# Scores ahead of values, norms for two batches, and first weights loaded one stage ahead

### What does this kernel compute?

```python
x = x + softmax_attention(layernorm(x), ctx, ctx)          # 16 heads of 16, causal
x = x + moe0(layernorm(x))   # 8 experts, 256 -> 684 -> 256; top 2 by distance to centroids
# linear attention: no softmax, so q (k^T v) with one 16x16 product per head
q, k, v = layernorm(x) @ Wq + bq, ctx @ Wk + bk, ctx @ Wv + bv
x = x + ((q @ k.T / 4) @ v) @ Wo + bo
x = x + moe1(layernorm(x))   # 16 experts, 256 -> 128 -> 256; top 4 by softmax logits
                             # + one shared expert
```

### Which lines change?

- Softmax stage: on TensorE, `scores(t + 1, 0)` is issued before `values(t, 0)` and no longer after it.
- First experts: the weight buffer lives from the first stage on, and the first two tiles' weights are loaded at the end of the softmax stage, behind the table that names their experts.
- The linear stage's small weights and the shared expert's weights are loaded during the first experts (step 4), into buffers that live through the program.
- Linear stage: norms for two batches at a time instead of four, so that all later operations come fewer steps behind (projection at step t - 6 for t - 8, copies of rows t - 14 for t - 20, scatter t - 16 for t - 21). The bias is no longer added by GpSimd. TensorE adds it to the projection as one more product of 128x256, ones by the bias divided by 128. The order on each engine changes too: ScalarE copies the rows after `copy_o` and no longer before it, and VectorE does `place` first in its step. There are four buffers of copies instead of three.

```diff
@@ softmax stage, sync and tensor @@
+        sp.wait_ge(tables_ready, 1)
+        for tile in range(2):
+            e = sp.value_load(W.table.expert[tile:tile + 1, 0:1], min_val=0, max_val=E0 - 1)
+            sp.dma_start(W.streamed[:, tile, :], D.gate_up0[bass.ds(e, 1), :, :].squeeze(0)).then_inc(W.early, 16)
...
+            if 0 <= t + 1 < B:
+                scores(t + 1, 0)
             if 0 <= t < B:
                 values(t, 0)
-            if 0 <= t + 1 < B:
-                scores(t + 1, 0)
@@ first_experts, sync @@
-        load_weights(0)
         load_rows(sp, 0)
-        load_weights(1)
         sp.dma_start(bias_2[:, :, :].rearrange("p e d -> p (e d)"), D.bias_20.partition_broadcast(P)).then_inc(bias_in, 16)
         load_rows(sp, 2)
         for t in range(NT):
+            if t == 4:
+                for dst, src in ((K.wkv, D.wkv), (K.wq, D.wq), (K.wo, D.wo), (K.gate_t, D.gate_t), (K.shared_up, D.shared_up)):
+                    sp.dma_start(dst[:, :, :], src).then_inc(K.small_loaded, 16)
...
@@ linear_attention_and_routing @@
-    YIN, XTWO, KVS, XS, XC, KVR = 3, 10, 3, 10, 3, 2
+    NB, NR = 2, 4
+    YIN, XTWO, KVS, XS, XC, KVR = 3, 8, 3, 9, 4, 2
...
-        def add_bias(b):
-            pool.wait_ge(x2_ready, b + 1)
-            wait(pool, x3_ready, b - 1)
-            pool.tensor_tensor(x2_biased[:, b % 2, :], x2[:, b % XTWO, :], bias_o[:, :], ALU.add).then_inc(biased, 1)
+        pool.tensor_scalar(K.bias_share[:, :], bias_o[:, :], 1.0 / P, None, ALU.mult).then_inc(biased, 1)
@@ gpsimd loop @@
-            if 0 <= t - 7 < B:
-                add_bias(t - 7)
-            if 0 <= t - 20 < B:
-                stamp(t - 20)
-            if 0 <= t - 21 < B:
-                scatter(t - 21)
+            if 0 <= t - 14 < B:
+                stamp(t - 14)
+            if 0 <= t - 16 < B:
+                scatter(t - 16)
@@ scalar loop, after the change @@
+            if t >= 2 and t % NB == 0 and t // NB - 1 < B // NB:
+                root(ln3, t // NB - 1, var3_ready, rooted3)
+            if 0 <= t - 4 < B:
+                copy_xn_t(t - 4)
+            if 0 <= t - 3 < B:
+                normalise_in(t - 3)
+            if t >= 8 and t % NB == 0 and t // NB - 4 < B // NB:
+                root(ln4, t // NB - 4, var4_ready, rooted4)
+            if 0 <= t - 4 < B:
+                copy_q(t - 4)
+            if 0 <= t - 10 < B:
+                copy_xs_t(t - 10)
+            if 0 <= t - 9 < B:
+                normalise_out(t - 9)
             if 0 <= t - 5 < B:
-                normalise_in(t - 5)
...
+                copy_o(t - 5)
             if 0 <= t - 14 < B:
-                copy_xs_t(t - 14)
-            if 0 <= t - 20 < B:
-                copy_rows(t - 20)
...
+                copy_rows(t - 14)
@@ vector @@
-            dve.tensor_tensor(x3[:, b, :], out_ps[:, :], x2_biased[:, b % 2, :], ALU.add).then_inc(x3_ready, 1)
+            dve.tensor_tensor(x3[:, b, :], out_ps[:, :], x2[:, b % XTWO, :], ALU.add).then_inc(x3_ready, 1)
...
+            if (t - 16) % MB == 0 and 0 <= (t - 16) // MB < MACROS:
+                place((t - 16) // MB)
+            if t >= 2 and t % NB == 0 and t // NB - 1 < B // NB:
+                sharpen(ln3, t // NB - 1, rooted3, xn_ready, norm3_ready)
+            if 0 <= t - 6 < B:
+                add_attention(t - 6)
@@ tensor @@
         def project(b):
+            wait(pe, x3_ready, b)
+            pe.matmul(out_ps[:, :], K.ones[:, :], K.bias_share[:, :], start=True, stop=False)
             pe.wait_ge(o_copied, b + 1)
-            wait(pe, x3_ready, b)
             for k in range(CH):
-                last = pe.matmul(out_ps[:, :], o_t[:, b % 2, k, :], wo[:, k, :], start=(k == 0), stop=(k == CH - 1))
+                last = pe.matmul(out_ps[:, :], o_t[:, b % 2, k, :], wo[:, k, :], start=False, stop=(k == CH - 1))
```

More of the change, by code:

```diff
@@ L191, in attention_and_routing @@
     x_got, ctx_got = [sem(f"x_got{k}") for k in range(3)], [sem(f"ctx_got{k}") for k in range(2)]
+    tables_ready = sem("tables_ready")
     res_got, row_put, table_step = [sem(f"res_got{k}") for k in range(2)], sem("row_put"), sem("table_step")
@@ L551, in _ @@
         dve.tensor_copy(pad_i[:, :], run0[:, :]).then_inc(run_ready, 1)
-        tile_tables(dve, K, W.table, run0[:, :], table_step)
+        tile_tables(dve, K, W.table, run0[:, :], table_step).then_inc(tables_ready, 1)
     @block.tensor
@@ L706, in tile_tables @@
     chain.link(dve.tensor_copy(table.rows_in[:, :], rows[:, :]))
-    chain.link(dve.tensor_scalar(table.expert[:, :], expert[:, :], float(experts - 1), None, ALU.min))
+    return dve.tensor_scalar(table.expert[:, :], expert[:, :], float(experts - 1), None, ALU.min)
 def first_experts(nc, ctx, D, K, W):
@@ L725, in first_experts @@
     bias_2 = sb("bias_2", [P, E0, DIM])
-    w_gu = sb("w_gu", [P, WB, GU0_WIDTH])
+    w_gu = W.streamed
     QUAD = 32
@@ L771, in _ @@
         for t in range(NT):
+            if t == 4:
+                for dst, src in ((K.wkv, D.wkv), (K.wq, D.wq), (K.wo, D.wo), (K.gate_t, D.gate_t), (K.shared_up, D.shared_up)):
+                    sp.dma_start(dst[:, :, :], src).then_inc(K.small_loaded, 16)
+                sp.dma_start(K.bias_q[:, :], D.bias_q).then_inc(K.small_loaded, 16)
+                sp.dma_start(K.bias_kv[:, :], D.bias_kv.partition_broadcast(P)).then_inc(K.small_loaded, 16)
+                sp.dma_start(K.bias_o[:, :], D.bias_o.partition_broadcast(P)).then_inc(K.small_loaded, 16)
+                sp.dma_start(K.shared_down[:, :], D.shared_down).then_inc(K.small_loaded, 16)
             if t + 3 < NT:
@@ L881, in _ @@
             pe.wait_ge(rows_t_copied, t + 1)
-            pe.wait_ge(weights_in[t % WB], 16 * (t // WB) + 16)
+            if t < 2:
+                pe.wait_ge(W.early, 32)
+            else:
+                pe.wait_ge(weights_in[t % WB], 16 * (t // WB) + (16 if t % WB == 2 else 0))
             wait(pe, gated, t)
@@ L925, in linear_attention_and_routing @@
     for ln, tag in ((ln3, "ln3"), (ln4, "ln4")):
-        ln.stat, ln.mv = sb(tag + "_stat", [P, 2, 6]), sb(tag + "_mv", [P, 2, MB, 2])
-        ln.v, ln.log, ln.r, ln.sq, ln.scale, ln.shift = (sb(f"{tag}_{n}", [P, 2, MB]) for n in ("v", "log", "r", "sq", "scale", "shift"))
+        ln.stat, ln.mv = sb(tag + "_stat", [P, 2, 6]), sb(tag + "_mv", [P, NR, NB, 2])
+        ln.v, ln.log, ln.r, ln.sq, ln.scale, ln.shift = (sb(f"{tag}_{n}", [P, NR, NB]) for n in ("v", "log", "r", "sq", "scale", "shift"))
     logits, top_val, top_idx = sb("logits", [P, MB, E1]), sb("top_val", [P, MB, 8]), sb("top_idx", [P, MB, 8], U32)
@@ L950, in linear_attention_and_routing @@
         sem(n) for n in ("lg_done", "lg_read", "gap_ready", "top_exped", "picked_ready", "px_done", "px_read", "slots_ready", "copied", "stamped", "logged"))
-    LAST = B + 22
+    LAST = B + 17
     block = ctx.enter_context(nc.Block(no_gpsimd_drain=True))
@@ L972, in _ @@
         load_y(0)
[L973 to L977, removed]
         load_y(1)
@@ L985, in _ @@
                 load_y(t + 3)
-            if 2 <= t - 1 < B:
-                load_ctx(t - 1)
+            if 2 <= t + 1 < B:
+                load_ctx(t + 1)
             if t >= B:
@@ L1031, in _ @@
         nc.scalar.preload_act_table_set("natural_log_exp_and_others")
-        act.wait_ge(weights_in, 16 * 7)
+        act.wait_ge(K.small_loaded, 16 * 9)
         logs = 0
@@ L1038, in root @@
             act.wait_ge(ready, m + 1)
-            act.activation(ln.log[:, m % 2, :], ln.v[:, m % 2, :], ACT.Ln).then_inc(logged, 1)
+            act.activation(ln.log[:, m % NR, :], ln.v[:, m % NR, :], ACT.Ln).then_inc(logged, 1)
             act.wait_ge(logged, logs)
-            act.activation(ln.r[:, m % 2, :], ln.log[:, m % 2, :], ACT.Exp, scale=-0.5).then_inc(done, 1)
+            act.activation(ln.r[:, m % NR, :], ln.log[:, m % NR, :], ACT.Exp, scale=-0.5).then_inc(done, 1)
         def normalise_in(b):
-            m, j = b // MB, b % MB
+            m, j = b // NB, b % NB
             act.wait_ge(norm3_ready, m + 1)
             wait(act, xn_t_done, b - 1)
-            act.activation(xn[:, b % 2, :], x2[:, b % XTWO, :], ACT.Identity, bias=ln3.shift[:, m % 2, j:j + 1],
-                           scale=ln3.scale[:, m % 2, j:j + 1]).then_inc(xn_ready, 1)
+            act.activation(xn[:, b % 2, :], x2[:, b % XTWO, :], ACT.Identity, bias=ln3.shift[:, m % NR, j:j + 1],
+                           scale=ln3.scale[:, m % NR, j:j + 1]).then_inc(xn_ready, 1)
         def copy_xn_t(b):
@@ L1071, in normalise_out @@
             wait(act, copied, b - XS + 1)
-            act.activation(xs[:, b % XS, :], x3[:, b, :], ACT.Identity, bias=ln4.shift[:, m % 2, j:j + 1],
-                           scale=ln4.scale[:, m % 2, j:j + 1]).then_inc(xs_ready, 1)
+            act.activation(xs[:, b % XS, :], x3[:, b, :], ACT.Identity, bias=ln4.shift[:, m % NR, j:j + 1],
+                           scale=ln4.scale[:, m % NR, j:j + 1]).then_inc(xs_ready, 1)
         def copy_xs_t(b):
```

(90 more changed lines are left out.)

14 lines of the change are left out of this document (4 added, 10 removed).

### What does the profiler show before the change?

One profiled execution on the slowest core, in us unless ns is written; L12 is line 12 of the kernel. 1 busy time (PEld: TensorE's weight loads), 2 busy tenths in 40 slices (PEclk: granted clock), 3 DMA queues, 4 the chain that ended last, 5 costly groups with the idle time before them and its releaser, 6 DMA issues. The chain is left out here.

```text
span 1597.9 us, 33826 instructions
## 1 busy us (share of the span) xinstructions
PE 1315.1 (82%) x8964; PEld 1068.9 (67%) x8995; DVE 756.8 (47%) x2640; ACT 646.3 (40%) x1973; POOL 625.3 (39%) x836
## 2 busy tenths in 40 slices
PE   6888888842999999999999949877761299999967
PEld 2444444432999999999999926655551188888755
DVE  5557777650333333333333346755442055555558
ACT  5777777721222222222222214444453133333345
POOL 3335666661111111111111101155667455555568
PEclk9999999955999999999999979989975599999989
DMA  4222333226777777777777463344223445455478
GB/s 121 73 74 86 101 103 95 89 86 185 246 226 237 221 224 234 224 220 239 223 221 238 137 214 114 94 124 127 83 77 119 126 151 156 154 159 153 135 271 281
DMA packets 203958, 257.27 MB, mean 161 GB/s; under 512 B 108560, under 2 KB 172176, under 8 KB 194128
## 3 DMA queue, kind: packets, MB, share of 16 engines
q1 hardware_dynamic: 182608, 200.06, 41.6%
q0 software_dynamic: 19488, 53.34, 9.2%
q10 hardware_dynamic: 1680, 1.71, 0.5%
HBM read 197.50 MB, written 63.56 MB: 163 GB/s over the span
## 5 line engine op out<-in xcount | busy, mean ns | idle before, releaser
L789 POOL DMA_INDIRECT y_dram<-e_y,e_index x71 | 69.4, 977 | 452.0 <-DVE e_y L834 438.7
L876 PE MATMUL e_y_ps<-down_sb,e_hidden 128*128 x852 | 195.5, 379 | 0.0
L811 ACT ACTIVATE e_gate<-e_gate_ps,e_w_gu 128x128 f32<-128x128 f32 x284 | 81.2, 368 | 265.5 <-PE e_gate_ps L867 258.3
L1370 POOL DMA_INDIRECT y_dram<-e_y,e_index x143 | 138.3, 967 | 122.6 <-DVE e_index L1399 113.4
L867 PE MATMUL e_gate_ps<-e_rows_t,e_w_gu 128*128 128x128 f32 x1136 | 139.9, 277 | 39.3 <-DVE e_rows_t L839 39.3
L827 DVE SCALAR_TENSOR_TENSOR e_hidden<-e_up_ps,e_w_gu,e_gate 128x128 f32<-128x128 f32 x284 | 79.9, 344 | 192.2 <-PE e_up_ps L867 192.2
L876 PEld LDWEIGHTS e_y_ps<-down_sb,e_hidden 128*128 128x128 f32 x852 | 156.4, 190 | 18.4
L867 PEld LDWEIGHTS e_gate_ps<-e_rows_t,e_w_gu 128*128 128x128 f32 x1136 | 139.3, 194 | 42.9 <-issue 39.4
L1016 POOL DMA_INDIRECT rows_dram<-l_copies,l_slot_i x128 | 126.9, 991 | 82.3 <-issue 45.4
L1444 PE MATMUL e_gu_ps<-gate_up_sb,e_rows_t 128*128 x572 | 155.6, 395 | 1.0 <-issue 0.4
L332 ACT ACTIVATE probs_sb<-s_ps,row_neg_sb 128x128 f32<-128x128 f32 x512 | 149.8, 408 | 3.3 <-DVE row_neg_sb L409 3.2
(11 more groups left out here) (197 smaller groups left out, 2397.8 us busy)
## 6 DMA issues: line engine op xcount, KB each, us to landing
e_w_gu<-gate_up SPq DMA_DIRECT2D x71, 1393.5 KB, 6.3
e_rows<-rows_dram SPq DMA_DIRECT2D x143, 128.5 KB, 2.1
c_y_in<-y_dram SPq DMA_DIRECT2D x32, 512.0 KB, 5.2
e_rows<-rows_dram SPq DMA_DIRECT2D x560, 16.0 KB
l_y_in<-y_dram SPq DMA_DIRECT2D x32, 256.0 KB
down_sb<-down SPq DMA_DIRECT2D x32, 192.0 KB
x_in_sb<-x SPq DMA_DIRECT2D x32, 128.0 KB
ctx_t_sb<-ctx_t SPq DMA_DIRECT2D x32, 128.0 KB, 2.2
```

The costliest lines, as they stand in the source:

```text
L789: pool.indirect_dma_start(out=D.y0, out_offset=at_rows(index[:, t % RB, :]), in_=y[:, t % YB, :], in_offset=None).then_inc(y_out[t % YB], 16)
L811: last = act.activation(gate[:, t % 2, c, :], gate_ps[:, c, :], ACT.Silu, bias=bias(t, c, slice(0, P)))
L876: last = pe.matmul(y_ps[t % 2][:, :], hidden[:, t % 2, c, :], W.down[:, bass.ds(e, 1), c, :].squeeze(1), start=(c == 0), stop=(c == NCH - 1))
L1370: pool.indirect_dma_start(out=D.y1, out_offset=at_rows(index[:, t % IB, :]), in_=y[:, t % YB, :], in_offset=None).then_inc(y_out[t % YB], 16)
```

### What were the times without the change?

| stretch, us | what runs | PE busy, us | DVE | ACT | POOL | granted clock |
|---|---|---|---|---|---|---|
| 60 to 240 | softmax attention | 151.67 | 121.50 | 138.74 | 89.72 | 0.99 |
| 560 to 860 | first experts | 300.00 | 100.21 | 75.00 | 46.98 | 1.00 |
| 1000 to 1020 | linear attention, no scatters yet | 19.61 (121 instructions) | 15.22 | 11.01 | 2.56 | 1.00 |
| 1100 to 1200 | linear attention with scatters | 68.12 (356 instructions) | 45.86 | 49.07 | 59.63 | 0.82 |
| 1200 to 1400 | last scatters, second experts | 135.62 | 75.13 | 66.95 | 116.00 | 0.81 |

### What happened to the run time?

New time over old: 0.9587, so faster.

The changed kernel took 1530.88 us (median of four runs, 1528.01 to 1533.06), the kernel before 1595.83 us beside it (four runs, 1591.03 to 1602.88). The ratio is 0.9587, with a 95% interval of 0.9554 to 0.9619: faster by 4.1%. The forecast was 1494 us in a range of 1460 to 1535, so the direction and the range held, but 97 us were forecast and about 65 came.

What follows compares the result with a forecast made beforehand. The linear stage was taken as bound by the hand-over between TensorE and GpSimd, not by either engine. 1591.5 - 65 (linear) - 7 (first experts) - 24 (softmax) - 1 (combination) = 1494 us, range 1460 to 1535.

Steps and rivals of the forecast that it cites:

- this loop: Linear stage: ScalarE copies four rows' worth ahead of `copy_o`, for which the next projection waits; change takes copies off it.
- GpSimd's 80 us of waiting ahead of the bias: Linear stage: GpSimd lost 80 us waiting to add the bias; taking the bias off the loop counted towards the gain.
- Linear pace and stage: 65 us forecast: Linear stage: about 6.2 us a batch, first scatter near 1005, last near 1190; 65 us saved, earlier start included.
- an allowance for routing: Linear stage: allowance for new waits at choose and place, already taken into the 65 us; its size is not stated.
- 6.2 as the pace: Linear stage: 6.2 us a batch, set by TensorE (5.3 plus half a 1.1 us projection) and VectorE's doubled norm chains.
- TensorE's 5.3 us a batch: Linear stage, 1000 to 1020 us: TensorE nearly full, 121 instructions, some 5.3 us a batch at clock 1.00.
- Softmax stage: 24 us forecast: Softmax stage: scores fill TensorE's 1.0 us a batch wait for `copy_o`; 0.8 us on 31 batches gained, 24 us.
- First experts: 7 us forecast: First experts: with weights loaded early, TensorE starts about 7 us sooner; the rest of the stage stays.
- Combination: 1 us forecast: Combination at the end of the kernel: gains 1 us.
- The strongest way to the other side: Linear stage: two-batch norm chains, bias product and choose make steps 10 us, not 7; 1610 us; over 1% slower: 0.02.

### Why was the prediction right in direction and range, with two thirds of its gain?

The main cause of the measured 65 us is the schedule of the linear attention stage. With the whole stage put back to its old form and everything else kept new, the kernel took 1577.64 us instead of 1530.88, and the stage 334.9 us instead of 292.3. Two parts of that schedule were shown by runs, a third is read from traces:

- **ScalarE's order.** With only the row copies put back ahead of the copy that the projection waits for, the kernel took 1550.53 us, and the projections came at 7.25 us a batch on average instead of 6.57. The old loop ran over both engines: projection, transpose behind it, ScalarE's copies of 1.32 us, then the copy for the next projection. The prediction named this loop, and that step was right.
- **Shorter distances by norms for two batches.** With norms for four and the old distances (the scatter one step later still), in the new order, it took 1551.78 us. The ends of the pipe were 5.1 and 16.4 us longer; the pace was 6.39 us a batch, so the new schedule loses some 5.4 us in between of what the shorter pipe gives. The tail is long because GpSimd issues a batch's four scatters in 5.3 us and is the last engine at work there.
- **VectorE's order, not isolated by a run.** Routing chooses the experts of four batches at a time and then places their rows in the experts' lists. Before, TensorE stood 4.82 us once every four batches until VectorE had done the placing, which VectorE did last in its step, besides 1.89 us for each choice of experts. With the placing first in the step the 4.82 us are 1.09, and the 1.89 us stay, also in the kernel with ScalarE's copies put back; that kernel takes 31.9 to 33.3 us for four batches with routing, where the kernel before took 34.3.

Undone alone, the first two lengthen the stage by 17.1 and 16.1 us, together 33.2 of the 42.6 us. The rest was not separated: the other changes of order, VectorE's among them, the fourth copy buffer, and that several faults at once may cost more than each alone.

- **The bias off GpSimd: a wrong reason.** The prediction counted GpSimd's 80 us of waiting ahead of the bias as part of the lost time and took the bias out of the loop as a gain. With the bias on GpSimd again, and so without TensorE's product for it, the kernel took 1530.94 us at the same 6.57 us a batch, though GpSimd again waited 62.2 us. In the trace of the kernel before, nobody but GpSimd waited for the biased sums (3.4 us, ahead of its own scatters). It arrived early and waited for the very sums that everyone waits for.
- **Linear pace and stage: 65 us forecast, 44.4 measured.** This term was mis-sized, and in part by its own arithmetic. The forecast put the first scatter at 1005 us and the last at 1190, on an axis where the stage's stretch begins at 923.8, and took off 5.5 us as an allowance for routing: 271.7 us for the stage, which took 292.3. The first scatter was to come 81.2 us behind the stretch's start and came after 90.1. From first to last scatter (31.75 batches) the forecast had 185 us, which is 5.8 us a batch, though it named 6.2 as the pace; at 6.2 it would have been 196.9 us. The run took 202.2, which is 6.4 a batch. So of the 20.6 us that were missing, 8.9 lie ahead of the first scatter and the rest behind it, where the gap between 5.8 and 6.2 was larger (11.9 us) than that between 6.2 and what was measured (5.3 us); the allowance covered 5.5.
- **What holds the pace.** Ahead of the routing the steps took 4.9 to 5.9 us, faster than forecast. With it four steps take 28.4 to 29.8 us, one of them 10.5 us. In that step TensorE stands 1.09 us, for which the profile names no engine, and 1.89 us behind VectorE's choice of experts, and then runs 4.9 us at a mean granted clock of 0.65, part of it at the 1.2 GHz level; its projection took 1.91 us where 1.13 is usual. The Trainium skill, "TensorE: Matmul & The Clock Gate", section "Part 1: The HAM clock gate", says that the clock depends on how busy the engine was a short time ago; this trace agrees, with 1.00 in the stretch of the stall (0.63 us busy of 3.10) and 0.65 in the full one behind it. The change did not bring this in: in the kernel before, the 7 us behind the stall of 4.82 us ran at 0.58. But the forecast took TensorE's 5.3 us a batch from a stretch at 1.00 and had no term for it. Moving the prefix sums half a step later cut that step to 8.2 us and gained only 2 us overall (1528.92 us), as the steps beside it grew. VectorE was busy 11.62 of 13 us there. That its work for routing and norms, handed over in a fixed order, sets the pace fits this, but no run lightened it.
- **Softmax stage: 24 us forecast, 14.0 measured.** The mechanism was right. TensorE waited 24.1 us (25 times) for ScalarE's `copy_o` ahead of the values, and after the swap it no longer does; with the old order alone put back the kernel took 1546.44 us and the stage's last scatter came 12.3 us later. The size was off: of 1.0 us a batch the forecast let 0.8 through, and 0.4 us came back as a new wait for the copy of the next queries (10.4 us, 26 times), which stands later on ScalarE.
- **First experts: 7 us forecast, 0.6 measured.** TensorE started 9.9 us behind the stage's first load instead of 16.5 us, as forecast. But that first load came 8.0 us behind the last scatter instead of 4.8 us, and the stage ran 2.0 us longer from its first to its last scatter (521.6 for 519.6). The later first load is no accident of one execution: in the six other kernels with the early weights it came 8.8 to 9.7 us behind the last scatter. The early weights, 2.8 MB, are issued at 343.5 us, ten microseconds ahead of the last scatters at 353.4, and the small weights in step 4 of the stage stand on the queue among the rows. That these transfers are what delays the others is argued from the times alone; no run took them away. A difference of 0.6 us says little either way, as this stage took 555.5 to 561.3 us over the seven kernels that have it in the new form.
- **Combination: 1 us forecast, 1.3 measured.** Right, and small.
- **Not forecast: 6.4 us in the second experts.** Their code is the same. In the profiles of the other kernels this stage took 255.7 to 259.8 us, and 260.9 and 254.5 lie just outside, at the two ends. The two longest, 260.9 and 259.8, are the two kernels with the old linear stage, and the six others took 254.5 to 258.3; whether that is more than spread stays open.

The strongest way to the other side, norm chains that make a linear step cost 10 us, did not come about: against norms for four batches the pace is 0.18 us a batch slower, and not all of that need be the norms.

### What carries over to other kernels?

In a skewed pipeline with a fixed order on each engine, no engine need be full for the pace to be set: follow one step around the engines, and put whatever nobody waits for in this step (here 1.3 us of row copies) behind what the next step begins with. A long wait of a lightly loaded engine is no cost unless someone waits for that engine; look at who waits for it before counting it as a gain. Fewer steps between first and last operation shorten the pipe's ends: here two steps ahead of the first projection gave 5.1 us, and four fewer behind the last gave 16.4 us, where GpSimd needs 5.3 us a batch. A fix of one wait can bring up the next in the same engine's list: of 24.1 us of waiting in the softmax stage 14.0 came through. And when a forecast names both a pace and two end points, divide the one by the other: here they disagreed by 12 us.

### What did the runs show of the hardware?

TensorE's granted clock dropped behind short stalls in a full stage: about 3 us with 0.63 us of work in 3.10, and then 4.9 us at a mean of 0.65, in which the two kinds of product of the projection took 1.05 and 1.91 us instead of 0.68 and 1.13. These two alone cost 1.15 us more. From the mean clock, an estimate of the most that the stretch cost is 4.9 x 0.35 = 1.7 us; at the next such stall, from 1082 us on, it was 7.0 us at 0.55, by the same estimate 3.2 us. None of this is in the wait that the profile lists.

Stages with the same code differ from one execution to the next by more than some of the terms that were being added up: over the seven profiles with the new first experts that stage took 555.5 to 561.3 us, and the second experts took 254.5 to 260.9 us over all eight. A term of 5 us in such a stage can't be read from a single pair of traces.
